# f16 parts for the value and output products of a causal attention, 16 products for the gate sums of the next one, and two queues for its first loads

## The diff under test

- Values (pairs 1 to 7) and the output product (units 0 to 30) take three f16 products of high and low parts in place of one f32 product. GpSimd splits `wv` and `wo` once at the start. For each unit ScalarE writes the high part of the context and GpSimd the low part; the output product moves from turn +5 to turn +9 behind its unit.
- The feed-forward weights are split before they are transposed; the transposes are f16, two for one before, into one bank; one copy takes both parts out.
- Gate sums: 2 products for each group of 32 partitions and each gate, not 8, so 16 in all and not 64. With it the order of the rows changes, and the DRAM tensors get the order (quarter, head, token).
- The last gate rows are loaded by two queues, half each (SyncE, ScalarE). `identb` is made by GpSimd in the stage before; the unread products go from 17 to 15 and from 4 to 3. `masked`, an output nobody reads, becomes bf16.

```diff
@@ schedule of the first attention
                     if ys[-1][0] == "wt":
-                        SPLIT[turn + 2] = ys[-1][1]
+                        HIGH[turn - 4] = ys[-1][1]
+                        SPLIT[turn - 3] = ys[-1][1]
+                        NORMED.append(turn + 2)
                     if ys[-1][0] == "sum":
                         SCALED[turn + 4] = ys[-1][1]
-                        due.setdefault(turn + 5, []).insert(0, ("yo", ys[-1][1]))
+                        CAST[turn + 6] = ys[-1][1]
+                        LOW[turn + 7] = ys[-1][1]
+                        due.setdefault(turn + 9, []).insert(0, ("yo", ys[-1][1]))
@@ gpsimd
+            pool.tensor_copy(wv_part[0][:, :, :], wv[:, 2:, :]).then_inc(s_hw, 1)
...
+            pool.tensor_tensor(wo_part[1][:, :, :], wo[:, :, :], wo_part[0][:, :, :], ALU.subtract).then_inc(s_ws, 1)
...
+            def weight_split(g):
+                pool.wait_ge(s_fh, g + 1)
+                pool.tensor_tensor(raw_part[:, 1, :], weight_rows(g), raw_part[:, 0, :], ALU.subtract).then_inc(s_fl, 1)
...
+            def context_low(u):
+                pool.wait_ge(s_ch, u + 1)
+                pool.tensor_tensor(ctxn_part[:, u % 2, 1, :], ctxn[:, :], ctxn_part[:, u % 2, 0, :], ALU.subtract)\
+                    .then_inc(s_cl, 1)
@@ scalar
+            def context_high(u):
+                act.wait_ge(s_cx, u + 1)
...
+                act.activation(ctxn_part[:, u % 2, 0, :], ctxn[:, :], ACT.Copy).then_inc(s_ch, 1)
+
+            def weight_high(g):
...
+                act.activation(raw_part[:, 0, :], weight_rows(g), ACT.Copy).then_inc(s_fh, 1)
...
-                    act.activation(w_hi, w_full, ACT.Copy).then_inc(s_fh, 1)
-                    if i:
-                        act.wait_ge(s_fl, i)
-                    act.activation(w_stage_t[:, :], ps_y[:, :], ACT.Copy).then_inc(s_yf, 1)
+                    act.activation(*weight_group(i), ACT.Copy).then_inc(s_yf, 1)
@@ tensor, values
-                    mm = pe.matmul(out[:, t * P:(t + 1) * P], xt[:, (4 * g + t) * P:(4 * g + t + 1) * P],
-                                   wv[:, 2 * p:2 * p + 2, :].rearrange("m h d -> m (h d)"), start=True, stop=True)
+                    for m, (x_at, w_at) in enumerate(((0, 0), (0, 1), (1, 0))):
+                        w = wv_part[w_at][:, 2 * p - 2:2 * p, :].rearrange("m h d -> m (h d)")
+                        mm = pe.matmul(out[:, tokens], x_part[:, g, x_at, tokens], w, start=m == 0, stop=m == 2)
@@ tensor, output product
-                    pe.wait_ge(s_cx, i + 1)
-                    last = pe.matmul(ps_y[:, :], wo[:, i // NQ, :], ctxn[:, i % 2, :], start=True, stop=True)
+                    pe.wait_ge(s_cl, i + 1)
...
+                    for m, (w_at, c_at) in enumerate(((0, 0), (0, 1), (1, 0))):
+                        last = pe.matmul(ps_y[:, :], wo_part[w_at][:, i // NQ, :], ctxn_part[:, i % 2, c_at, :],
+                                         start=m == 0, stop=m == 2)
@@ loads of the gate rows
-    def load_g(eng, u):
+    def load_g(eng, u, halves=(0, 1)):
...
-            load_g(sp, 0)
+            load_g(sp, 0, (0,))
@@ tensor, gate sums
             for m in (1, 0):
-                for j in range(NJ):
-                    if m == 1 and j % 2 == 0:
-                        pe.wait_ge(s_ca, j // 2 + 1)
+                for odd in range(2):
                     for t in range(4):
+                        if m == 1 and odd == 0:
+                            pe.wait_ge(s_ca, t + 1)
+                        j = 2 * t + odd
                         mm = pe.matmul(ps_g[m][32 * t:32 * t + 32, 0:JB],
-                                       slide[:, m, t, NJ - 1 - j:5 * NJ - 1 - j],
-                                       cgate[:, j * JB:(j + 1) * JB], start=j == 0, stop=j == NJ - 1,
+                                       slide[:, m, 1 - odd:1 - odd + 2 * H1],
+                                       cgate[:, j * JB:(j + 1) * JB], start=odd == 0, stop=odd == 1,
                                        skip_group_check=True)
-            keep_busy(ps_t, 17)
+            keep_busy(ps_t, 15)
@@ scalar, after the gate parts
+            act.wait_ge(s_dg, 16 * GATE_STORES)
+            load_g(act, 0, (1,))
@@ second attention
-            for _ in range(4):
+            for _ in range(3):
                 pe.matmul(ps_e[:, 1, 1, :], ident[:, :], xt[:, 0:QC], start=True, stop=True)
...
-            dve.tensor_copy(identb[:, :], ident[:, :]).then_inc(s_cv, 1)
```

More of the change, by code:

```diff
@@ L74, in build @@
         wo = sb("wo", [P, NPAIR, P])
+        wv_part = [sb(f"wv_{part}", [P, H0 - 2, D0], F16) for part in ("hi", "lo")]
+        wo_part = [sb(f"wo_{part}", [P, NPAIR, P], F16) for part in ("hi", "lo")]
         bq = sb("bq", [P, NPAIR])
@@ L91, in build @@
         pv_raw = sb("pv_raw", [P, 2, QC])
-        ctxn = sb("ctxn", [P, 2, QC])
+        ctxn = sb("ctxn", [P, QC])
+        ctxn_part = sb("ctxn_part", [P, 2, 2, QC], F16)
         ones2 = sb("ones2", [P, 2, 32])
@@ L96, in build @@
         later = sb("later", [P, QC])
-        masked = sb("masked", [P, 2, QC])
+        masked = sb("masked", [P, 2, QC], BF16)
         squares = sb("squares", [P, NH, P], BF16)
-        w_stage_t = sb("w_stage_t", [P, QC])
+        raw_part = sb("raw_part", [P, 2, QC], F16)
+        ident16 = sb("ident16", [P, P], F16)
         expo = sb("expo", [P, 2, 3])
@@ L120, in build @@
         s_fl = sem("s_fl")
+        s_id = sem("s_id")
         s_up = sem("s_up")
@@ L147, in build @@
         s_cx = sem("s_cx")
+        s_ch = sem("s_ch")
+        s_cl = sem("s_cl")
         TURNS = [(u, kt) for u in range(NU) for kt in range(4 * (u % NQ) + 4)]
@@ L172, in build, with weight_rows, weight_group @@
         BEND = [sum(4 * (w % NQ + 1) for w in range(u + 1)) for u in range(NU)]
-        def weight_group(g, part):
+        turned = ps_y[:, :].bitcast(F16).rearrange("p (a n) -> p a n", a=2)
+        def weight_rows(g):
+            name, o = FGROUPS[g]
+            return raw[name][:, :, :].rearrange("p o n -> p (o n)") if o is None else raw[name][:, o, :]
+        def weight_group(g):
             name, o = FGROUPS[g]
             if o is None:
-                return wt_part[name][:, part, 0, :], ps_y[:, :]
-            return wt_part[name][:, part, :, o * P:(o + 1) * P], ps_y[:, :].rearrange("p (i q) -> p i q", q=P)
+                return wt_part[name][:, :, 0, :], turned
+            return wt_part[name][:, :, :, o * P:(o + 1) * P], turned.rearrange("p a (i q) -> p a i q", q=P)
         def width(b):
@@ L233, in plan @@
             return before, turns, after
-        SCALED, SPLIT = {}, {}
+        SCALED, SPLIT, NORMED, HIGH = {}, {}, [], {}
+        CAST, LOW = {}, {}
         BEFORE, PLAN, AFTER = plan()
@@ L316, in _ @@
                 pool.memset(ones2[:, h, 16 * h:16 * h + 16], 1.0).then_inc(s_cst, 1)
+            pool.tensor_copy(ident16[:, :], ident[:, :]).then_inc(s_id, 1)
             for g in range(4):
@@ L330, in _ @@
                 pool.tensor_tensor(lo_w, w_stage[n], hi_w, ALU.subtract).then_inc(s_ws, 1)
[L332 to L344, removed]
+            pool.wait_ge(s_ldw["v"], 16)
@@ new lines, in _ @@
+            pool.tensor_copy(wv_part[0][:, :, :], wv[:, 2:, :]).then_inc(s_hw, 1)
+            pool.wait_ge(s_hw, 3)
+            pool.tensor_tensor(wv_part[1][:, :, :], wv[:, 2:, :], wv_part[0][:, :, :], ALU.subtract).then_inc(s_ws, 1)
+            pool.wait_ge(s_ldw["o"], 48)
+            pool.tensor_copy(wo_part[0][:, :, :], wo[:, :, :]).then_inc(s_hw, 1)
+            pool.wait_ge(s_hw, 4)
+            pool.tensor_tensor(wo_part[1][:, :, :], wo[:, :, :], wo_part[0][:, :, :], ALU.subtract).then_inc(s_ws, 1)
@@ new lines, in weight_split, with weight_norms @@
+            def weight_split(g):
+                pool.wait_ge(s_fh, g + 1)
+                pool.tensor_tensor(raw_part[:, 1, :], weight_rows(g), raw_part[:, 0, :], ALU.subtract).then_inc(s_fl, 1)
+            def weight_norms():
+                pool.wait_ge(s_sq, len(FGROUPS) - 1)
+                pool.tensor_tensor(norms[:, 0:NH, :], norms[:, 0:NH, :], sc_wide[:, :, :], ALU.mult).then_inc(s_nr, 1)
+                pool.wait_ge(s_nr, 1)
+                pool.tensor_tensor(norms[:, 0:NH, :], norms[:, 0:NH, :], sc_wide[:, :, :], ALU.mult).then_inc(s_nr, 1)
+                pool.wait_ge(s_nr, 2)
+                pool.tensor_tensor(norms[:, 4:6, :], norms[:, 2:4, :], norms[:, 2:4, :], ALU.mult).then_inc(s_nr, 1)
+                pool.tensor_tensor(norms[:, 0, :], norms[:, 0, :], norms[:, 1, :], ALU.mult).then_inc(s_nr, 1)
@@ L348, in scale @@
                 pool.wait_ge(s_rb[u % 2], 64 * (u // 2 + 1))
-                if u >= 2:
-                    pool.wait_ge(s_yp, AT["yo", u - 2] + 1)
-                pool.tensor_tensor(ctxn[:, u % 2, :], pv_raw[:, u % 2, :], rbc[:, u % 2, :], ALU.mult).then_inc(s_cx, 1)
+                if u >= 1:
+                    pool.wait_ge(s_cl, u)
```

(105 more changed lines are left out.)

## The computation

```python
# first attention
q = einsum('bpm,hmd->bphd', x, Q_w) + Q_b          # k and v likewise
logits = where(causal, -1e5, einsum('bqhd,bkhd->bhqk', q, k) / sqrt(64))
attn = einsum('bhqk,bkhd->bqhd', softmax(logits), v)
out = einsum('bqhd,hdm->bqm', attn, O_w) + O_b
# feed-forward: weights w1, w2 (512x128), h1, h2 (512x512), w3 (128x512)
h = silu(tlin(x, w1)) * tlin(x, w2); h = gelu(tlin(h, h1)); h = gelu(tlin(h, h2)); tlin(h, w3)
# second attention: Gaussian gates
c = tanh(q @ wfq + bfq + (mean(q) @ wfg + bfg))     # split into 16 heads of 8
P = sigmoid(sum(c * up, -1)) * S;  Z = sigmoid(sum(c * uz, -1)) * S
scores = q k^T / sqrt(8) - 2 * (j - P)^2 / Z^2
```

## Where the time went without the edit

| what | value |
|---|---|
| median of 3 runs | 1714.67 us (1713.35 to 1714.8) |
| profiled execution: own time, span | 1715.76 us, 1713.8 us |
| busy: PE, DVE, ACT, POOL | 1625.4, 1224.6, 1074.3, 764.4 us |
| first attention, to the next stage's first matmul | 0 to 828.7 us |
| feed-forward, then gates | to about 984, to 1007 us |
| second attention and the end | to 1713.8 us |
| output product L555 | 64 matmuls, f32, two for each of the 32 units |
| value projection L502 | 224 matmuls of pairs 1 to 7, f32 |
| gate sums L1258 | 128 matmuls from 984.49 us, 7.11 us in all |
| PE idle at the end of the first attention | 3.64 us for POOL acc, then 6.66 us for POOL ctxn |

### Profiler output for the unedited kernel

One profiled execution on the slowest core, in us unless ns is written; L12 is line 12 of the kernel. 1 busy time (PEld: TensorE's weight loads), 2 busy tenths in 40 slices (PEclk: granted clock), 3 DMA queues, 4 the chain that ended last, 5 costly groups with the idle time before them and its releaser, 6 DMA issues. The chain is left out here.

```text
span 1713.8 us, 32687 instructions
## 1 busy us (share of the span) xinstructions
PE 1625.4 (95%) x12636; PEld 518.1 (30%) x12636; DVE 1224.6 (71%) x2620; ACT 1074.3 (63%) x1325; POOL 764.4 (45%) x467
## 2 busy tenths in 40 slices
PE   7899999999999999999599999999999999999996
PEld 3232333323232333322244432222222222222232
DVE  6767666675757666671467566889889898888965
ACT  2344544545454545444355546999999899998984
POOL 4578788878788788889324223000300030000012
PEclk8899999999999999999799985999999999999998
DMA  5100000000000000000201460111211122111000
GB/s 118 32 14 14 8 14 14 7 20 8 14 13 14 7 11 17 8 20 7 34 4 47 110 144 2 25 25 25 44 25 25 25 52 37 29 25 25 2 2 25
DMA packets 76509, 46.88 MB, mean 27 GB/s; under 512 B 22270, under 2 KB 75202, under 8 KB 76354
## 3 DMA queue, kind: packets, MB, share of 16 engines
q1 hardware_dynamic: 75010, 43.55, 12.2%
q10 hardware_dynamic: 1344, 1.25, 0.2%
HBM read 25.66 MB, written 9.31 MB: 20 GB/s over the span
## 5 line engine op out<-in xcount | busy, mean ns | idle before, releaser
L1770 ACT ACTIVATE probs<-ps_e 128x1024 f32<-128x1024 f32 x512 | 522.6, 1025 | 61.4 <-PE ps_e L1870 43.5
L369 POOL TENSOR_TENSOR acc<-acc,probs 128x1024 f32<-128x1024 f32 (+3 forms) x256 | 503.5, 1967 | 76.6 <-ACT probs L422 55.0
L422 ACT ACTIVATE probs<-ps_e 128x1024 f32<-128x1024 f32 (+1 forms) x320 | 285.9, 902 | 371.0 <-PE ps_e L591 125.1
L2009 DVE TENSOR_REDUCE maxpart<-ps_r 128x1 f32<-128x512 f32 x722 | 454.2, 683 | 47.0 <-PE ps_r L1842 47.0
L1880 PE MATMUL ps_o<-probs,v 128*9 128x256 f32 (+1 forms) x3952 | 314.3, 390 | 1.3 <-ACT probs L1770 1.3
L608 PE MATMUL ps_o<-probs,v 128*64 128x512 f32 (+3 forms) x1280 | 309.6, 563 | 0.2 <-ACT pv_raw L429 0.2
L1870 PE MATMUL ps_e<-qrows,krows 62*128 62x512 bf16 x1024 | 298.5, 385 | 1.4 <-DMA qrows<-maxrow 1.0
L1842 PE MATMUL ps_r<-krows,qrows 60*128 60x512 bf16 x873 | 289.8, 394 | 2.5 <-DVE maxpart L2009 1.5
L698 DVE TENSOR_REDUCE maxpart<-ps_x 128x2 f32<-128x1024 f32 x192 | 234.5, 1222 | 75.0 <-PE ps_x L516 75.0
L1703 POOL TENSOR_SCALAR nrows<-krows 60x4096 bf16<-60x4096 bf16 x3 | 31.6, 10549 | 323.5 <-DMA krows<-k_rows 323.4
L701 DVE CUSTOM_DVE_ANT_0 masked<-ps_x,later 128x128 f32<-128x128 f32 (+3 forms) x256 | 115.0, 486 | 60.7 <-PE ps_x L516 59.6
(11 more groups left out here) (325 smaller groups left out, 1703.2 us busy)
## 6 DMA issues: line engine op xcount, KB each, us to landing
qrows<-q_rows SPq DMA_DIRECT2D x64, 192.0 KB
rbc<-rden SPq DMA_DIRECT2D x128, 64.0 KB, 2.1
q_rows<-parts_q SPq DMA_DIRECT2D x24, 128.0 KB, 2.4
k_rows<-parts_k SPq DMA_DIRECT2D x24, 128.0 KB, 2.4
krows<-k_rows SPq DMA_DIRECT2D x16, 192.0 KB, 5.0
w_rows<-parts_w SPq DMA_DIRECT2D x6, 256.0 KB, 2.6
qrows<-a_rows SPq DMA_DIRECT2D x64, 24.0 KB
qrows<-w_rows SPq DMA_DIRECT2D x64, 24.0 KB
```

Source lines behind the costliest of these rows:

```text
L369: pool.tensor_tensor(acc[:, u % 2, :, o:], acc[:, u % 2, :, o:], probs[:, turn % RING, :, o:], ALU.add)\
L422: act.activation(probs[:, turn % RING, :, o:], ps_e[:, turn % 2, :, o:], ACT.Exp, scale=1.0 / math.sqrt(D0))\
L1770: act.activation(probs[:, HG * (turn % 2) + hh], ps_e[:, e % 2], ACT.Exp).then_inc(s_ex, 1)
L2009: dve.reduce_max(maxpart[:, at:at + 1], ps_r[:, k, :], AX.X).then_inc(s_bf[k], 1)
```

## Measured

The kernel needs nearly the same time, 0.3% less.

The changed kernel takes 1709.82 us (median of 20 runs, 1706.04 to 1714.74); the kernel before, run beside it, 1714.93 us (20 runs, 1712.98 to 1716.41). The ratio is 0.997, interval 0.9963 to 0.9976: faster by 5 us, where 12 were forecast.

What follows compares the result with a forecast made beforehand. TensorE was taken to bound the first attention; 6 (output products) + 4 (values) + 1 (context waits) - 2 (GpSimd) + 3 (gates) = 12 us saved, so 1703 us, range 1696 to 1709.

Steps and rivals of the forecast that it cites:

- An f32 product of 512 columns costs 0.85 us, three f16 ones 0.65, and a group of values falls by 0.15: First attention: output products save 6 us over 31 units, value products 4 us over 28 groups.
- Ten microseconds of that come through: First attention: TensorE is busy nearly all the time to about 814 us, so savings of 6 and 4 us should show.
- The transposes of the weights are even: Transposes of the weights: taken as even, with no gain or loss in the sum.
- GpSimd takes back 2 us at the end: End of the first attention: TensorE already waits for GpSimd's last additions; GpSimd's added work costs 2 us.
- The waits for the context shrink by 1 us: First attention: the later output product may spare some of the waits for the context, 1 us.
- The gates bring 3 us: Gates and second attention's start: VectorE's chain sooner 0.6 us, fewer loads ahead of the barrier 1.4, fewer unread products 0.9.
- The clock as a risk of some microseconds either way: Second attention, about 1015 to past 1055 us: if the granted clock's fall to 0.50 moves, some microseconds come or go.
- The way to the other side: GpSimd paces the long units of all pairs: First attention: 43 us more on GpSimd turns the gain into a loss of 8, 1720 us; slower by over 0.2%: 0.06.

Runs made afterwards that it cites:

- gate half alone: Kernel before with only the new gate sums, row order, two queues, `identb` by GpSimd, 15 and 3 unread products: 1717.37 us, ratio 1.0006.
- another kernel with this attention: Changed kernel with 22 unread products behind the gate sums, not 15; its last pair took 101.44 us, the kernel 1707.31 us.
- the other four kernels with both halves: Changed kernel with VectorE's low part in units 28 to 30 (1704.21 us), later output products (1705.91), 22 unread products (1707.31), or VectorE and 22 (1704.25).

## Afterwards

### Why the prediction missed the size

The forecast was 1703 us in a range of 1696 to 1709, 12 us faster than the kernel before; measured were 1709.82 us against 1714.93, 5 us faster. The direction was right, the size was not. Two steps failed, and both in the same way: the change made TensorE idle at a place where it had worked, and its granted clock fell to half behind that.

**The main cause of the measured time is the last pair of heads of the first attention.** It is the largest loss, and undone it brings most back. There GpSimd sets the pace; the change gave it a low part to make for each unit and gave TensorE three products that wait for it. TensorE sat idle for 2.74 and 2.15 us, its granted clock fell to 0.50, and the pair took 102.2 us in place of 97.9. With VectorE writing these three low parts and nothing else changed, the pair took 98.0 us and the kernel 1704.21 us, beside 1715.85 for the kernel before: a ratio of 0.9939 (0.9926 to 0.9951), where the change has 0.997 (0.9963 to 0.9976). **The second is the gate half**, forecast at 3 us and worth nothing (1 us slower, within the noise of its runs). Against the forecast's own terms this one is even the larger miss: about 4 us, where the loss to GpSimd was forecast at 2 us and came out at 4.4.

- *An f32 product of 512 columns costs 0.85 us, three f16 ones 0.65, and a group of values falls by 0.15.* Too small. Start to start the output product fell from 1.05 to 0.76 us and the values from 1.09 to 0.77 (0.29 and 0.32 saved). Eight f16 products of 512 columns in a row took 1.89 us with a tail of 0.38 for the last, so one follows the other by (1.89 - 0.38) / 7 = 0.216 us. The Trainium skill, page "TensorE: Matmul & The Clock Gate", section "Wait — 56ns, not 53.3ns?", has 215.7 ns from start to start for back-to-back matmuls of 512 columns at full clock. The trace agrees. The pace among equals, 0.85 and 0.65 us, leaves out what the rows show around a product that stands between others: some 0.2 us for the f32 one, 0.1 for the f16 ones.
- *Ten microseconds of that come through.* About so, but by two errors that cancel, which is luck. A pair in the middle was forecast to save 1.4 us. TensorE's work in it fell by 2.1 us and its length by 1.3: TensorE idled 2.8 us in it, not 2.0, mostly for VectorE's maxima. From the end of the second unit to the start of the last pair, six and a half pairs, 9.4 us came through in every trace. The changed kernel was 11.1 us in front there; the other 1.7 arose in the first 78 us. The gate half alone, with the old attention, also gained 1.2 us in these, and the granted clock from 40 to 80 us was 0.90 in both and 0.84 in the kernel before, so most of it is scatter.
- *The transposes of the weights are even.* Right: start to start 0.58 us before, 0.55 after.
- *GpSimd takes back 2 us at the end.* **This step failed.** The forecast saw that GpSimd was busy 190 of 220 us there and that TensorE waited for its last additions, but priced only a later end. It took no account of two things. First, where GpSimd sets the pace, TensorE's savings are worth nothing. Second, the low part stands in GpSimd's order behind additions that lag (the context was ready at 761.6 us, its low part at 769.5), and TensorE's output product is in order too, so a late low part stops the scores as well. The pair gave back 4.4 us, and 3.6 in the trace of another kernel with this attention. It had this weakness before: one wait of 2.85 us for GpSimd's context, and a clock of 0.66 in the 5 us behind it. In sum TensorE waited hardly longer for GpSimd than before (14.8 us against 13.9), but a wait in the middle of the pair costs the clock of work that is still to come. With the low parts on VectorE TensorE waited even longer, 15.5 us, nearly all of it at the pair's end, and the pair took 98.0 us. With the three products moved 3 turns later and GpSimd's work untouched the pair took 99.1 us and the kernel 1705.91 us: some 3 us were the wait with the clock behind it, 1 us the work.
- *The waits for the context shrink by 1 us.* No: within the last pair they were 0.76 and 2.85 us before, 0.28, 2.74 and 2.15 after, and for the last unit's context 6.66 before and 6.70 after; outside this pair there were none in either.
- *The gates bring 3 us.* **This step failed too.** The gate half alone measured 1717.37 us against 1715.85, a ratio of 1.0006 (0.9997 to 1.0015). Up to the barrier the parts cancel: 22.77 us from the first gate sum before, 22.87 after. VectorE's chain came 0.7 us sooner, near the 0.6 that were forecast, but not by the wait that was named: its reciprocal came no sooner, as other work of VectorE stood before it, and the gain arose at the second sigmoid, for whose sums ScalarE had waited 3.07 us. Two queues shortened the issue of the loads by 1.1 us (forecast 1.4). But the stores of the a rows took 1.5 and 1.6 us to issue where they had taken 0.9 and 1.1. Whether the order of the rows did it is open, as the first two of these stores, in the same new order, took 0.9 as before. Behind the barrier, the third unread product did not save 0.9 us: the gate sums had been part of what kept TensorE busy. They now end 4.1 us sooner, with two unread products fewer behind them, so TensorE sat idle for 6.8 us before the barrier, and the three products behind it ran at 0.50: 5.46 us, not 2.8. With 22 of them behind the sums, and not 15, the three took 2.81 us and the kernel 1707.31 us (ratio 0.995, 0.9937 to 0.9962).
- *The clock as a risk of some microseconds either way.* It was named for the stretch behind 1015 us, which stayed as long as it was (at 0.50 for some 45 us in both). It struck elsewhere, at places which the change itself had made idle: from 1.00 to 0.50 behind the wait of 2.74 us in the last pair and behind the 6.8 us before the barrier. The Trainium skill, page "TensorE: Matmul & The Clock Gate", section "Part 1: The HAM clock gate (the "warmup" mystery)", says that this gate has two states, that an idle array falls to the slower one and that activity releases it. The traces agree on the two states (values in between stand only in stretches with a step in them) and on the fall at both places. They differ on the release: from 1015 to 1045 us TensorE was busy 4.7 to 5.0 us of every 5 in the kernel before, and the clock stayed at 0.50; there the measurement decides.
- *The way to the other side: GpSimd paces the long units of all pairs.* Not so. In a middle pair it was busy 83.4 of 95.7 us and did not hold TensorE.

Sum by the traces: 11.1 ahead, less 4.4 in the last pair, 1.0 up to the barrier and 1.8 behind it, 0.8 regained: 4.7 us. The 1.0 lies in the feed-forward stage, ahead of the gates, and looks like a scatter of that execution: the granted clock in the first 26 us of that stage was 0.72, and 0.76 in the kernel before, which is 1 us of full clock; the other four kernels with both halves had between -0.3 and 0.1 us up to the barrier. VectorE's low part and the 22 products together measured 1704.25 us (ratio 0.9934, 0.992 to 0.9947), no less than VectorE's alone within the intervals, though the trace shows both places repaired. Whether the two losses add stays open.

### What to carry to other kernels

Read the limit stretch by stretch: a stage may be held by one engine for seven eighths of its length and by another in the last eighth, where there is no next pair to prepare. Work moved to a helper engine is cheap only where that engine is ahead; the place to look is whether other engines already wait for it, not its share of busy time. When work is taken from TensorE in a chain that others limit, count what it did for the clock, and fill the same stretch as before.

### What the runs showed of the hardware

- One wait of 2.74 us cost more than itself: the clock was at 0.84 in the 5 us that hold it, 0.50 in the next 5, 0.63 in the third, and the starved GpSimd lost some 3 us of work in them.
- The same subtraction of 128x512 elements that GpSimd does in 1.16 us took VectorE 1.18, 2.82 and 2.18 us in the last pair, beside a nearly full GpSimd. It still paid, since VectorE had time there: 42 us of work in 98.
- The clock stays low over long stretches in which TensorE is nearly always busy. These rows of the kernel before hold the start of the second attention, 4.7 to 5 us busy in 5, at 0.50:

```profile
1015.00:1020.00 5.00, 4.91 (x12) 1.31 (x12) 3.26 (x9) 2.52 (x8) 1.00 (x1) 0.51 1.08 158
1020.00:1025.00 5.00, 5.00 (x12) 0.93 (x11) 2.86 (x10) 2.74 (x6) 0.00 (x0) 0.50 0.74 131
...
1030.00:1035.00 5.00, 4.74 (x11) 1.22 (x10) 2.80 (x8) 2.72 (x6) 3.30 (x2) 0.50 0.00 2
```

- The change widened the scatter: 8.7 us between the fastest and the slowest of 20 runs, where the kernel before had 3.4 (and 4.9 over 15 runs beside the experiments). Over these 20 the time goes with the mean granted clock, from 1706.04 us at 0.966 to 1714.74 us at 0.959, with a correlation of -0.89. Which stretch differs from run to run is not shown.
